# A bf16 matmul of 512 columns in every step of a recurrence, and 24 ahead of it

### Which function is being tuned?

```python
Wx = ((flat - mean) * jax.lax.rsqrt(var + BN_EPS) * gamma + beta).reshape(B, T, H)
Vt = V.T
def step(yt, wx_t):
    yt = jax.nn.sigmoid(wx_t + yt @ Vt)
    return (yt, yt)
y0 = jnp.zeros((B, H), dtype=Wx.dtype)
_, ys = jax.lax.scan(step, y0, jnp.swapaxes(Wx, 0, 1))
return jnp.swapaxes(ys, 0, 1)
...
t = t + _L1_ffn_ref(_ln_t(t), L1_ffn_W, L1_ffn_V, L1_ffn_gamma, L1_ffn_beta)
```

### What was edited?

TensorE gets 24 matmuls ahead of the recurrence's loop and one more at the end of each step. Each multiplies the bf16 identity matrix (128 x 128) with 512 columns of the bf16 constant `spread` and writes PSUM bank 7, which nobody reads in this stage; none waits for a semaphore or signals one. ScalarE's loop now begins with step 0: GpSimd raises `out_ready` by 2 with an extra memset at the start, and the waits on `out_ready` count from there.

```diff
+WARM = 24
...
-            load_res(0, 0, False)
+            load_res(2, 0, False)
...
-                    load_res(quarters, at, True)
+                    load_res(sp.snap(n * QUARTERS + QUARTERS + 2), at, True)
                     store(at)
-            sp.wait_ge(S["out_ready"], QUARTERS * n_blocks)
+            sp.wait_ge(S["out_ready"], QUARTERS * n_blocks + 2)
...
                     m.then_inc(S["step_mm"], 1)
+
+                    busy()
+
+            def busy():
+
+                pe.matmul(ps[:, 7, :], ident_b[:], spread[:, 0:4, :], start=True, stop=True, skip_group_check=True)
+            for _ in range(WARM):
+                busy()
             with steps_loop(pe, 0, n_blocks * BLK // PAIR) as n:
...
         def scan_act(ac):
-            def steps(n, h, first):
-                if not first:
-                    ac.wait_ge(S["out_ready"], 2 * n + h - 1)
+            def steps(n, h):
+                ac.wait_ge(S["out_ready"], 2 * n + h + 1)
...
-            steps(0, 0, True)
-            steps(0, 1, True)
-            with steps_loop(ac, 1, n_blocks * BLK // PAIR) as n:
-                steps(n, 0, False)
-                steps(n, 1, False)
+            with steps_loop(ac, 0, n_blocks * BLK // PAIR) as n:
+                steps(n, 0)
+                steps(n, 1)
...
             pl.memset(scan_fill, 0.0).then_inc(S["fill_ready"], 1)
+            pl.memset(y[:, 0], 0.0).then_inc(S["out_ready"], 2)
             pl.memset(y[:, 1], 0.0).then_inc(S["y_ready"], 1)
```

### What did one profiled run look like?

How to read it: one execution, slowest core, us unless ns; L and a number is a source line. 1 busy time by engine, 2 the same in 40 slices (tenths; PEclk the granted TensorE clock), 3 DMA queues, 4 the chain that set the end, 5 groups by cost and what they waited for, 6 DMA issues and landing times.

```text
span 9047.1 us, 159947 instructions
## 1 busy us (share of the span) xinstructions
PE 6611.5 (73%) x56757; PEld 3447.5 (38%) x56757; DVE 5228.2 (58%) x8044; ACT 2299.9 (25%) x6466; POOL 3665.8 (41%) x2668
## 2 busy tenths in 40 slices
PE   6888888888888888888888888888855555555554
PEld 2344333444343434433344434343433333333333
DVE  6877777777877787778777777778700000000000
ACT  1222222222222222222222222222222222222222
POOL 4555555555555555555555555555400000000000
PEclk8888888888888888888888888888855555555555
DMA  0000000000000000000000000000000000000000
GB/s 13 11 11 16 11 11 11 16 11 11 11 15 12 11 11 11 16 11 11 11 16 11 11 11 15 12 11 11 13 21 21 21 21 21 21 21 21 21 21 16
DMA packets 149312, 128.84 MB, mean 14 GB/s; under 512 B 16024, under 2 KB 116512, under 8 KB 149280
## 3 DMA queue, kind: packets, MB, share of 16 engines
q1 hardware_dynamic: 149280, 128.43, 4.6%
HBM read 78.07 MB, written 50.33 MB: 14 GB/s over the span
## 4 chain that ended last, share of the span: by engine, by line
PE 39%; issue 30%; DVE 22%; ACT 4%; DMA 2%; POOL 2%; DVEq 1%; SPq 0%; POOLq 0%; ACTq 0%
PE ps L747 6%; PE ps L539 6%; PE ps L784 5%; PE ps L626 4%; DVE prod_d L1060 3%; PE ps L814 2%; PE ps L703 2%; DVE win L1146 2%; DMA out<-hs 2%; PE ps L597 2%; DVE win L1278 1%; PE ps L687 1%; PE ps L746 1%; DVE rden L1102 1%; DVE win L1267 1%
## 5 line engine op out<-in xcount | busy, mean ns | idle before, releaser
L324 PE MATMUL ps<-hs,v_rec 128*32 128x8 f32 x32768 | 1216.0, 212 | 1220.3 <-ACT hs L337 1216.3
L486 POOL TENSOR_TENSOR prod_p<-q,k_pad 128x512 f32<-128x512 f32 x768 | 1237.1, 1640 | 624.6 <-PE ps L626 616.0
L324 PEld LDWEIGHTS ps<-hs,v_rec 128*32 128x32 f32 x32768 | 828.3, 141 | 1608.6 <-ACT hs L337 1603.9
L290 DVE TENSOR_SCALAR ps<-hs,tiny 128x256 f32<-128x256 f32 x128 | 92.8, 726 | 2308.3 <-ACT hs L337 2303.3
L337 ACT ACTIVATE hs<-ps 128x8 f32<-128x8 f32 x4096 | 728.1, 178 | 1711.6 <-PE ps L324 1709.1
L1267 DVE TENSOR_TENSOR ev<-ps,v_pad 128x512 f32<-128x512 f32 x1280 | 837.4, 684 | 377.6 <-PE ps L703 377.6
L353 POOL TENSOR_TENSOR hs<-hs 128x256 f32<-128x256 f32 x128 | 109.1, 852 | 2330.2 <-ACT hs L337 2330.2
L784 PE MATMUL ps<-win,wproj 128*128 128x512 f32 x1152 | 709.2, 701 | 319.6 <-DVE win L1278 317.0
L703 PE MATMUL ps<-eT,spread 120*128 120x512 bf16 x1600 | 613.9, 444 | 384.6 <-DVE win L1267 370.8
L474 POOL TENSOR_TENSOR rs<-var,minus_half 128x4 f32<-128x4 f32 (+1 forms) x256 | 308.0, 1203 | 1414.6 <-DVE var L1031 1374.8
L1060 DVE TENSOR_TENSOR prod_d<-q,k_pad 128x512 f32<-128x512 f32 x832 | 743.6, 924 | 5.9 <-ACT q L875 5.9
(11 more groups left out here) (206 smaller groups left out, 11591.3 us busy)
## 6 DMA issues: line engine op xcount, KB each, us to landing
xh<-x_halo SPq DMA_DIRECT2D x64, 384.0 KB, 3.3
xres<-x_halo SPq DMA_DIRECT2D x64, 256.0 KB, 3.4
xb_scratch<-xb SPq DMA_DIRECT2D x64, 256.0 KB, 3.6
wx_scratch<-wx SPq DMA_DIRECT2D x64, 256.0 KB, 2.0
hs<-wx_scratch SPq DMA_DIRECT2D x32, 512.0 KB, 3.9
hs<-xb_scratch SPq DMA_DIRECT2D x32, 512.0 KB, 4.3
out<-hs SPq DMA_DIRECT2D x32, 512.0 KB, 5.1
ok<-valid SPq DMA_DIRECT2D x64, 20.0 KB, 1.8
```

Of the source, the lines that this page charges most:

```text
L324: m = pe.matmul(psZ[32 * g:32 * g + 32, h, IMGS * j:IMGS * (j + 1)], v_rec[:, 32 * g:32 * g + 32], prev, start=False, stop=True, skip_grou ...
L486: pl.tensor_tensor(rows(prod_p[:, n % POOL_RING, :]), rows(q[:]), head_shift(k_pad, SEQ[BY_POOL[n]]), ALU.mult).then_inc(S["prod_pool"], 1)
```

### How long did it take before?

| | before |
|---|---|
| time, median of 3 runs | 9047.26 us (9046.69 to 9049.76) |
| the profiled execution's own time | 9048.96 us |
| its span in the trace | 9047.1 us |
| TensorE matmul busy | 6611.5 us (73%) |
| VectorE busy | 5228.2 us (58%) |
| ScalarE busy | 2299.9 us (25%) |
| GpSimd busy | 3665.8 us (41%) |
| mean granted TensorE clock | 0.762 |
| step matmuls (line 324), 32768 records | 1216.0 us busy, 212 ns each, 1220.3 us idle before them |
| sigmoids (line 337), 4096 | 728.1 us busy, 178 ns each, 1711.6 us idle before them |

### Faster or slower?

The edit cost 8.2% of the run time.

| | before | after |
|---|---|---|
| time, median | 9048.51 us (4 runs, 9046.69 to 9052.02) | 9791.76 us (4 runs, 9785.24 to 9797.88) |
| ratio to before | | 1.0821, 95% interval 1.0804 to 1.0837 |
| span of the profiled execution | 9047.1 us | 9783.5 us |
| mean granted TensorE clock | 0.762 | 0.745 |
| TensorE matmul busy | 6611.5 us | 8524.9 us |

The kernel became 8.2% slower. The loss is in the recurrence: from the first sigmoid to the last it took 2431.9 us before and takes 3176.5 us now, 744.6 us more; it starts 8 us earlier.

What follows compares the result with a forecast made beforehand. The prediction took the recurrence as a chain of 4096 steps of 0.60 us on a slow-clocked TensorE. 9047 - 490 (faster steps) + 10 (collisions and the 24 matmuls) gave about 8567 us; it predicted 8565 us, range 8400 to 8790 us.

Steps and rivals of the forecast that it cites:

- The clock rises to 1.00 and stays there through the loop: TensorE in the recurrence: the added matmuls lift its clock from 0.50 to 1.00 for the whole loop.
- ScalarE's loop and the added memset weigh nothing: Cost side of the recurrence: starting ScalarE's loop at step 0 and GpSimd's extra memset add no time.
- The gain of a step at the high clock: Each of 4096 recurrence steps, 0.60 us long, gets 0.12 to 0.13 us shorter, about 490 us in all.
- ratio of 1.77 between the clocks: Eight short f32 records, 1.86 against 1.05 us, read as the two clock levels; would take 0.37 us to 0.21 us.
- The new matmul fits into the idle time of a step: In each step, 512 columns take about 0.22 us at the high clock and fit TensorE's 0.30 us idle, narrowly.
- slower case: Recurrence: clock stays 0.50, columns take 0.44 us, a step grows about 0.16 us, end near 9700 us; slower: chance 0.13.

### Why was the prediction wrong?

The main cause: the clock rose, stayed at 1.00 (2.4 GHz) for 64 steps, and fell to 0.50 (1.2 GHz) for the other 4032, because TensorE paused for 1.13 us when ScalarE, at the first turn of its loop, loaded its activation table for 1.28 us. The steps with their 512 columns never raised it again. From then on a step took 0.767 us, against 0.594 us before the change. With one sigmoid ahead of the loop, so that the loop needed no load, the same added matmuls gave 8856.3 us in place of 9791.8 us.

Point by point:

- **The clock rises to 1.00 and stays there through the loop.** The first half held: the 24 matmuls raised it. The second half is the step that failed. The argument was the share of busy time in two stretches (16.18 of 20 us at 1.00, half idle at 0.50). It takes the mean busy share for what the clock follows. Two measurements contradict that: the clock stayed at 0.50 over 3143 us in which TensorE's records covered 98%, and it fell behind one pause of 1.13 us that followed 35 us without any. The trace of the kernel before had a warning too: from 6560 to 6580 us the records cover 17.33 of 20 us, more than in the stretch that was read, and the clock there is 0.74. The Trainium skill (TensorE: Matmul & The Clock Gate, section "What's actually happening") puts it as "the default state is throttled, and activity releases the throttle". The traces agree in that 24 matmuls back to back brought the clock up, while without them it never came up in 3.1 ms.
- **"ScalarE's loop and the added memset weigh nothing."** This is where the pause came in and was overlooked. The first sigmoid moved from straight-line code into the loop, and with it the table load: 64 in place of 1. By themselves they cost 73.5 us (the loop change alone, without any added matmul, took 9121.2 us against 9047.7 us). With the added matmuls they cost 935.5 us (9791.8 us with the loads, 8856.3 us without), nearly all of it through the clock. That a pause of TensorE was the link was shown in two ways: filled with six more matmuls at each turn, the loads in place, the kernel took 8931.5 us; with the loads gone and nothing filled, 8856.3 us. In both the clock stayed at 1.00. With ScalarE's first 64 steps put back ahead of its loop the loads in the loop were gone as well, but a pause of 2.27 us at the loop's entry took the clock down in their place (9748.5 us). Length alone doesn't decide it: in that same run a pause of 1.31 us right behind the 24 matmuls and the first step left the clock at 1.00.
- **The gain of a step at the high clock, forecast as 0.12 to 0.13 us.** It was 0.048 us (0.594 to 0.546 us), so 4096 steps bring 197 us and not 490 us. From the first matmul to the sigmoid 0.37 us became 0.32 us, not 0.25 us. The prediction started from a ratio of 1.77 between the clocks (1.86 and 1.05 us) and took off something for the way to PSUM, too little. That ratio came from eight records of 128-column weights, whose loads alone took 1.78 us at one place and 0.97 us at the other. A step has 32-column weights and 8 moving columns: its eight loads went from 0.20 to 0.16 us, its matmuls from 0.30 to 0.25 us. Why so little of it gets shorter was not tested. The version without pauses gained 193 us (9049.5 to 8856.3 us), nearly all of it from this term. Even with the clock high to the end the forecast of 8565 us would have been 290 us too low.
- **The new matmul fits into the idle time of a step.** Right at the high clock: steps took 0.55 us with it, and without it too (two steps with only the 24 matmuls added). At the low clock it didn't fit, as the slower case of the prediction had it. That case put the growth of a step at 0.16 us and the end at 9700 us; measured were 0.173 us for each of 4032 steps, and 49 us for the table loads on top, 9792 us. The price of a step was right there; the way to the low clock was another.
- The slower case was given a chance of 0.13 and was argued from too little activity alone. That holds for raising the clock: without the 24 matmuls, and with ScalarE's first 64 steps ahead of its loop, the steps stayed at 0.50 and the kernel took 9757.2 us. That a pause can take a high clock down was not considered, though the kernel before shows a pause of 2.5 us at the entry of ScalarE's loop.

### What carries over to other kernels?

Before you pay for work that holds TensorE's clock up, look through the chain for every pause: loop turns, loop entries, table loads. One of 1.1 us undid the gain for 3.1 ms here (another of 1.3 us, right behind the 24 matmuls, did not), and filler that isn't strong enough to raise the clock again then only lengthens each step. When a loop of ScalarE begins with an activation, put one of the same function ahead of it, and count the table loads in the profile. And take the gain of a faster clock from a stretch of the same small matmuls at the high clock, not from larger ones: here it was 0.05 us of a step of 0.59 us.

### What did the hardware show beside that?

- The same mix of four small f32 matmuls and 512 bf16 columns in each step held the clock at 1.00 for 2.2 ms once it was there, and didn't raise it from 0.50 in 3.1 ms. Both states were stable, and the kernel's time was decided by which one it was in: 8856.3 us with the 24 matmuls ahead and no pause in the loop, 9757.2 us without the 24.
- How long a pause the clock outlasts isn't settled by the runs. In an otherwise gapless run of steps, idle times of 0.05 us at the loop turns did no harm, and pauses of 1.13 us (the changed kernel) and 2.27 us (with ScalarE's first 64 steps put back ahead of its loop), each behind 64 steps, took the clock down. In the second of these runs a pause of 1.31 us behind the 24 matmuls and one step did not: 34.6 us later the clock was still at 1.00. With the 24 matmuls but without the 512 columns in the steps, the third step behind a pause of 1.64 us already ran at the low clock.
- 512 bf16 columns followed each other in 0.43 us at 0.50, as the first of the 24 matmuls show, and in (1.69 - 0.39)/6 = 0.217 us at 1.00, where, with six more at each loop turn, seven of them took 1.69 us and one 0.39 us. The Trainium skill (TensorE: Matmul & The Clock Gate, section "Wait — 56ns, not 53.3ns?") gives 426.7 and 215.7 ns, and the traces agree.
- When ScalarE passed from 64 straight-line steps into its loop it stood still for 2.5 to 2.7 us, with no engine in the profile that it waited for. An 8 KB transfer of instructions starts inside this gap in the kernel before (at 6648.73 us) and in the changed kernel with those steps put back ahead of the loop (at 6647.82 us). That ScalarE waited for its instructions is likely by this, and not shown.
